# The first v tile ahead of the q and k norm sums, which a square of ones spreads in PSUM

## The edit

The scratch rows in DRAM (`scr_r`, its semaphore `s_rr`, `sk_row`) are gone. The first v tile is issued ahead of the sums. For the first 1024 tokens a 128x128 square of ones sums and spreads in one matmul, into banks 4 to 7, and ScalarE writes Ln and Exp straight into `rqb` and `rkb`. The other 1024 tokens are summed into one row each (banks 0 to 3), kept in SBUF, and spread after the last v tile; that spreading waits for the evictions of banks 4 to 7 where it waited for all evictions and for ScalarE. The loads of the second half wait for the spreading matmuls where they waited for its copies. The first block of `emit_p5` waits for the evictions of banks 0 to 3 where it waited for all.

```diff
@@ -989,12 +985,11 @@
         def _(sy):
             for s_, n_ in (part1_qw if half == 0 else part2_qw):
                 sy.wait_ge(s_.h, n_)
-            sy.wait_ge(s_rr.h, s_rr.n)
             if (half, fc - 2) in pf_free:
                 sy.wait_ge(s_ve.h, pf_free[(half, fc - 2)])
             elif half == 1:
-                sy.wait_ge(s_ve.h, chain_ve[0])
-                sy.wait_ge(s_ev.h, rqb_ready[0])
+                sy.wait_ge(s_ve.h, pf_free[(0, ND - 2 + fc)])
+                sy.wait_ge(s_pe.h, bcast_pe[0])
             c0 = half * HALF
             s_pf[buf].inc(sy.dma_start(
                 out=kpf[buf][:], in_=qkv_dram[DM + fc * 128:DM + (fc + 1) * 128,
@@ -1111,46 +1106,85 @@
         chain_ve[0] = m_d3[1]
         yT_fc_ve[half].append(m_d7[1])
 
-    def emit_bcast(half):
-        @blk.sync
-        def _(sy):
-            sy.wait_ge(s_rr.h, s_rr.n)
-            flat0 = scr_r[0].rearrange("a b -> (a b)").unsqueeze(0)
-            flat1 = scr_r[1].rearrange("a b -> (a b)").unsqueeze(0)
-            sy.dma_start(out=rqh_row[:], in_=flat0[:, half * HALF:(half + 1) * HALF])\
-                .then_inc(s_x.h, 16)
-            s_x.n += 16
-            sy.dma_start(out=rkh_row[:], in_=flat1[:, half * HALF:(half + 1) * HALF])\
-                .then_inc(s_x.h, 16)
-            s_x.n += 16
-        xl = s_x.n
-
+    s_gsum = S_("gsum")
+    s_gact = S_("gact")
+    bcast_pe = [0]
+
+    def emit_norm_sums(acc_ready, k_banks_free, v_banks_free):
         @blk.tensor
         def _(t):
-            t.wait_ge(s_x.h, xl)
-            t.wait_ge(s_ve.h, chain_ve[0])
-            t.wait_ge(s_ev.h, s_ev.n)
-            t.wait_ge(s_ev2.h, s_ev2.n)
-            t.wait_ge(s_se.h, s_se.n)
+            t.wait_ge(s_ve.h, acc_ready)
+            for s_, n_ in k_banks_free:
+                t.wait_ge(s_.h, n_)
+            for w_, acc in ((0, accq), (1, acck)):
+                for ni in range(2):
+                    ins = t.matmul(pb[4 + 2 * w_ + ni][:], ones_col[:, 0:1].to_broadcast([128, 128]),
+                                   acc[:, ni * 512:(ni + 1) * 512], start=True, stop=True)
+            s_gsum.inc(ins)
+            for s_, n_ in v_banks_free:
+                t.wait_ge(s_.h, n_)
+            for w_, acc in ((0, accq), (1, acck)):
+                for ni in range(2):
+                    ins = t.matmul(pb[2 * w_ + ni][0:1, :], ones_col[:],
+                                   acc[:, HALF + ni * 512:HALF + (ni + 1) * 512],
+                                   start=True, stop=True)
+            s_gsum.inc(ins)
+
+        @blk.scalar
+        def _(e):
+            e.wait_ge(s_gsum.h, 1)
+            for w_, dst in ((0, rqb), (1, rkb)):
+                for ni in range(2):
+                    ins = e.activation(dst[:, ni * 512:(ni + 1) * 512], pb[4 + 2 * w_ + ni][:],
+                                       AF.Ln, bias=ceps[:, 1:2], scale=1.0 / DM)
+            s_gact.inc(ins)
+            e.wait_ge(s_gact.h, 1)
+            e.activation(rkb[:], rkb[:], AF.Exp, scale=-0.5)
+            s_gact.inc(e.activation(rqb[:], rqb[:], AF.Exp, scale=-0.5))
+            e.wait_ge(s_gsum.h, 2)
+            for w_, row in ((0, rqh_row), (1, rkh_row)):
+                for ni in range(2):
+                    ins = e.activation(row[0:1, ni * 512:(ni + 1) * 512], pb[2 * w_ + ni][0:1, :],
+                                       AF.Ln, bias=ceps[0:1, 1:2], scale=1.0 / DM)
+            s_gact.inc(ins)
+            e.wait_ge(s_gact.h, 3)
+            e.activation(rqh_row[:], rqh_row[:], AF.Exp, scale=-0.5)
+            s_gact.inc(e.activation(rkh_row[:], rkh_row[:], AF.Exp, scale=-0.5))
+
+        @blk.vector
+        def _(v):
+            v.wait_ge(s_gsum.h, 2)
+            v.wait_ge(s_gact.h, 2)
+
+        bank_guard[1] = [(s_gact, 1)]
+        bank_guard[0] = bank_guard[0] + [(s_gact, 3)]
+
+    def emit_bcast():
+        free = list(bank_guard[1])
+
+        @blk.tensor
+        def _(t):
+            t.wait_ge(s_gact.h, 4)
+            for s_, n_ in free:
+                t.wait_ge(s_.h, n_)
             for i in range(2):
-                t.matmul(pb[i][:], ones1_f[:], rqh_row[:, i * 512:(i + 1) * 512],
+                t.matmul(pb[4 + i][:], ones1_f[:], rqh_row[:, i * 512:(i + 1) * 512],
                          start=True, stop=True)
             for i in range(2):
-                ins = t.matmul(pb[2 + i][:], ones1_f[:], rkh_row[:, i * 512:(i + 1) * 512],
+                ins = t.matmul(pb[6 + i][:], ones1_f[:], rkh_row[:, i * 512:(i + 1) * 512],
                                start=True, stop=True)
             s_pe.inc(ins)
+        bcast_pe[0] = s_pe.n
 
         @blk.vector
         def _(v):
-            v.wait_ge(s_pe.h, s_pe.n)
-            v.tensor_copy(rqb[:, 0:512], pb[0][:])
-            v.tensor_copy(rqb[:, 512:1024], pb[1][:])
-            v.tensor_copy(rkb[:, 0:512], pb[2][:])
-            ins = v.tensor_copy(rkb[:, 512:1024], pb[3][:])
+            v.wait_ge(s_pe.h, bcast_pe[0])
+            v.tensor_copy(rqb[:, 0:512], pb[4][:])
+            v.tensor_copy(rqb[:, 512:1024], pb[5][:])
+            v.tensor_copy(rkb[:, 0:512], pb[6][:])
+            ins = v.tensor_copy(rkb[:, 512:1024], pb[7][:])
             s_ev.inc(ins)
             v.wait_ge(s_ev.h, s_ev.n)
-        bank_guard[0] = [(s_ev, s_ev.n)]
-        rqb_ready[0] = s_ev.n
 
     def emit_qkv_attn():
         wsets["C"]["pre"] = [(s_atp, 2 * NT), (s_atp, 2 * NT)]
@@ -1291,45 +1325,6 @@
             qkv_chunk(idx, jc, acck[:])
             idx += 1
 
-        @blk.tensor
-        def _(t):
-            t.wait_ge(s_ve.h, s_ve.n)
-            t.wait_ge(s_ev.h, s_ev.n)
-            t.wait_ge(s_ev2.h, s_ev2.n)
-            t.wait_ge(s_se.h, s_se.n)
-            for w_, acc in ((0, accq), (1, acck)):
-                for ni in range(4):
-                    ins = t.matmul(pb[w_ * 4 + ni][0:1, :], ones_col[:],
-                                   acc[:, ni * 512:(ni + 1) * 512],
-                                   start=True, stop=True)
-                    s_pe.inc(ins)
-
-        @blk.scalar
-        def _(e):
-            e.wait_ge(s_pe.h, s_pe.n)
-            for w_, row in ((0, sq_t), (1, sk_row)):
-                for ni in range(4):
-                    ins = e.activation(row[0:1, ni * 512:(ni + 1) * 512],
-                                       pb[w_ * 4 + ni][0:1, :],
-                                       AF.Ln, bias=ceps[0:1, 1:2], scale=1.0 / DM)
-                    if w_ == 1 and ni == 3:
-                        s_se.inc(ins)
-            e.wait_ge(s_se.h, s_se.n)
-            e.activation(sq_t[0:1, 0:DM], sq_t[0:1, 0:DM], AF.Exp, scale=-0.5)
-            sedge(e, e.activation(sk_row[0:1, 0:DM], sk_row[0:1, 0:DM], AF.Exp,
-                                  scale=-0.5))
-        se_t = s_se.n
-
-        @blk.sync
-        def _(sy):
-            sy.wait_ge(s_se.h, se_t)
-            sy.dma_start(out=scr_r[0].rearrange("b c -> (b c)").unsqueeze(0),
-                         in_=sq_t[0:1, 0:DM]).then_inc(s_rr.h, 16)
-            s_rr.n += 16
-            ins = sy.dma_start(out=scr_r[1].rearrange("b c -> (b c)").unsqueeze(0),
-                               in_=sk_row[0:1, 0:DM])
-            s_rr.inc(ins, 16)
-
         part1_qw.extend((s_, s_.n) for s_ in s_qw)
 
         @blk.vector
@@ -1337,21 +1332,22 @@
             for s_ in s_asto:
                 v.wait_ge(s_.h, 32)
 
-        emit_bcast(0)
+        acc_ready = s_ve.n
+        k_banks = list(bank_guard[1])
         a3_loads(0, 0)
         for fc in range(ND):
-            i = idx
-            jc = 2 * ND + fc
             if fc + 1 < ND:
                 a3_loads(0, fc + 1)
-            qkv_chunk(i, jc, None)
+            qkv_chunk(idx, 2 * ND + fc, None)
+            if fc == 0:
+                emit_norm_sums(acc_ready, k_banks, list(bank_guard[0]))
             a3_chain(0, fc, v_in_at2=True)
             idx += 1
         a3_done_ve[0] = s_ve.n
         yT_ready_ve[0] = s_ve.n
         part2_qw.extend((s_, s_.n) for s_ in s_qw)
 
-        emit_bcast(1)
+        emit_bcast()
         a3_loads(1, 0)
 
     def emit_a3h1_hook(mi):
@@ -1414,7 +1410,10 @@
                         @blk.tensor
                         def _(t):
                             t.wait_ge(ld_s.h, ld_t)
-                            if half == 0 and sg == 0 and mi < 2:
+                            if half == 0 and sg == 0 and mi == 0:
+                                for s_, n_ in bank_guard[0]:
+                                    t.wait_ge(s_.h, n_)
+                            if half == 0 and sg == 0 and mi == 1:
                                 t.wait_ge(s_ev.h, p5_entry_ev)
                                 t.wait_ge(s_ev2.h, p5_entry_ev2)
                             first_tile = half == 0 and sg == 0 and mi == 0 and gi == 0
```

(4 more changed lines are left out.)

## The computation

```python
qkv = _rms(x) @ w_qkv.T
q, k, v = jnp.split(qkv, 3, axis=-1)
q = _rms(q)                      # x * rsqrt(mean(x * x, axis=-1) + EPS)
k = _rms(k)
w = jnp.exp(k)
kv_cum = jnp.cumsum(w * v, axis=1)
w_cum = jnp.cumsum(w, axis=1)
y = jax.nn.sigmoid(q) * (kv_cum / (w_cum + 1e-06))
uv = y @ w_swiglu.T
u, g = jnp.split(uv, 2, axis=-1)
return x + u * jax.nn.silu(g) @ w_out.T
```

## The kernel as it stood

| what | value |
|---|---|
| median of 3 runs | 5665.93 us (5652.18 to 6243.53) |
| the profiled execution's own time | 5651.97 us |
| its span, slowest core (cores 5611.8 to 5650.4) | 5650.4 us |
| TensorE busy | 4842.5 us (86%) |
| VectorE busy | 1353.6 us (24%) |
| ScalarE busy | 1116.6 us (20%) |
| GpSimd busy | 985.1 us (17%) |
| chain that ended last, by engine | PE 57%, DMA 29%, issue 4%, DVE 4%, ACT 3% |

### Profiler output for the unedited kernel

How to read it: one execution, slowest core, us unless ns; L and a number is a source line. 1 busy time by engine, 2 the same in 40 slices (tenths; PEclk the granted TensorE clock), 3 DMA queues, 4 the chain that set the end, 5 groups by cost and what they waited for, 6 DMA issues and landing times.

```text
span 5650.4 us, 59636 instructions; the slowest of 8 cores (5611.8 to 5650.4 us)
## 1 busy us (share of the span) xinstructions
PE 4842.5 (86%) x23292; PEld 2220.4 (39%) x23292; DVE 1353.6 (24%) x2153; ACT 1116.6 (20%) x1356; POOL 985.1 (17%) x1194
## 2 busy tenths in 40 slices
PE   2488877589989688999999999999999999369999
PEld 1233333234434233444444444434444444234444
DVE  3311111343338774101011010110111101431111
ACT  3100000342249773010110101101011010310000
POOL 0123332100000001112111121111211211024433
PEclk9889988789989899999999999999999999579999
DMA  9868779644435698769688696786977869967775
GB/s 256 196 127 163 147 150 166 176 168 112 119 100 145 140 183 140 117 112 131 110 123 117 112 120 111 116 120 108 129 116 120 122 111 129 282 215 203 188 207 145
DMA packets 215823, 826.50 MB, mean 146 GB/s; under 512 B 58606, under 2 KB 58862, under 8 KB 179706
## 3 DMA queue, kind: packets, MB, share of 16 engines
q0 software_dynamic: 175216, 619.99, 62.9%
q1 hardware_dynamic: 35724, 169.14, 9.3%
q10 hardware_dynamic: 4608, 33.56, 1.5%
HBM read 1702.26 MB, written 326.12 MB: 359 GB/s over the span
## 4 chain that ended last, share of the span: by engine, by line
PE 57%; DMA 29%; issue 4%; DVE 4%; ACT 3%; another core or an unknown queue 1%; POOL 0%; DVEq 0%; POOLq 0%; SPq 0%; ACTq 0%
PE pb L1431 21%; PE pb L562 15%; PE pb L1498 11%; DMA wst<-wgT_blk 8%; PE pb L1207 7%; DMA xs<-tmpout 6%; DMA wexp<-wexp_d,widx 5%; DMA lnd<-lnc 3%; DMA wob<-wout_blk 3%; DMA wst<-wuT_blk 1%; DMA wexp<-wexp_bf,widx 1%; PE pb L537 1%; PE pb L565 1%; PE pb L907 1%
## 5 line engine op out<-in xcount | busy, mean ns | idle before, releaser
L1431 PE MATMUL pb<-yT,wst 128*128 128x512 bf16 x8192 | 1807.2, 382 | 101.0 <-DMA wst<-wgT_blk 64.1
L562 PE MATMUL pb<-wexp,xgT 128*128 128x512 bf16 x4992 | 1206.6, 398 | 170.3 <-DMA wexp<-wexp_d,widx 150.5
L1431 PEld LDWEIGHTS pb<-yT,wst 128*128 128x128 bf16 x8192 | 796.4, 98 | 1112.0 <-issue 187.6
L1498 PE MATMUL pb<-wob,h_sg 128*128 128x512 bf16 x4096 | 920.1, 388 | 95.1 <-DVE tmpout L1516 54.1
L562 PEld LDWEIGHTS pb<-wexp,xgT 128*128 128x128 bf16 x4992 | 501.3, 102 | 808.7 <-issue 323.6
L1498 PEld LDWEIGHTS pb<-wob,h_sg 128*128 128x128 bf16 x4096 | 407.1, 100 | 608.1 <-issue 149.7
L1207 PE MATMUL pb<-lnT,wst 128*128 128x512 bf16 x2816 | 613.2, 381 | 8.3 <-DVE rkb L1149 2.7
L1448 ACT ACT_TABLE_LOAD x128 | 164.2, 1283 | 2273.9 <-PE pb L1431 2273.8
L1456 DVE TENSOR_TENSOR h_sg<-pb,silu_t 128x512 bf16<-128x512 f32 x128 | 88.5, 692 | 1537.3 <-ACT silu_t L1449 1537.3
L1207 PEld LDWEIGHTS pb<-lnT,wst 128*128 128x128 bf16 x2816 | 276.1, 98 | 346.4 <-issue 18.0
L488 ACT ACTIVATE ysb<-pb,gateb 128x512 f32<-128x512 f32 x156 | 107.3, 688 | 1425.5 <-PE pb L565 1396.7
(11 more groups left out here) (189 smaller groups left out, 2653.5 us busy)
## 6 DMA issues: line engine op xcount, KB each, us to landing
wst<-wuT_blk POOLq DMA_DIRECT2D x128, 512.0 KB, 5.7
wexp_bf<-wexp_d POOLq DMA_DIRECT2D x128, 512.0 KB, 7.9
wst<-wgT_blk POOLq DMA_DIRECT2D x128, 512.0 KB, 6.5
wob<-wout_blk POOLq DMA_DIRECT2D x32, 2048.0 KB, 19.4
xs<-tmpout POOLq DMA_DIRECT2D x256, 256.0 KB, 6.7
qkvd<-qkvsb SPq DMA_DIRECT2D x30, 1024.0 KB, 7.5
wst<-wqkvT_p POOLq DMA_DIRECT2D x44, 512.0 KB, 7.5
xst<-x SPq DMA_DIRECT2D x16, 1024.0 KB, 46.0
```

Source lines behind the costliest of these rows:

```text
L562: t.matmul(bank[:], xgT[b % 2][:, dt * 128:(dt + 1) * 128], wexp[side][:, ot * 8192 + dt * 512:ot * 8192 + (dt + 1) * 512], start=(dt == 0 ...
L1431: ins = t.matmul(pb[banks[ni]][:], wst[(wsets["C"]["i"] - 1) % 2][:, dt * 128:(dt + 1) * 128], yT[:, dt * S + half * HALF + ni * 512: dt * ...
L1498: ins = t.matmul(pb[6 + tc % 2][:], h_sg[:, dffc * HALF + tc * 128: dffc * HALF + tc * 128 + 128], wob[(wsets["D"]["i"] - 1) % 2][:, dffc ...
```

## On the chip

The kernel now needs 0.68% less time.

| what | before | after |
|---|---|---|
| the profiled execution's own time | 5651.97 us | 5620.35 us |
| its span, slowest core | 5650.4 us | 5618.8 us |
| mean span of the 8 cores | 5629.8 us | 5586.3 us |
| TensorE busy (share of the span) | 4842.5 us (86%) | 4827.3 us (86%) |
| VectorE, ScalarE busy | 1353.6, 1116.6 us | 1350.0, 1116.8 us |

The kernel became faster by 0.7%: a ratio of 0.9932 with a 95% interval of 0.9902 to 0.9961, about 38 us of 5660, between 22 and 55. (The plain medians, 5663.66 and 6060.58 us, don't answer this, since in some executions of both kernels the cores of one die ran at a lowered TensorE clock; the ratio leaves those out and compares 5620.35 and 5621.78 us with 5652.18, 5661.39 and 5665.93 us.) By engine sums hardly anything moved; the change acts mostly on waits.

The account below looks back on a forecast made before the run. Two joins around the half-0 chains were taken to bound the stage; 25 us at the first plus 13 at the second made 38 us (0.7%), from 5659 to a predicted 5622 us, range 5600 to 5646.

Parts of the forecast that it names:

- two joins in series: Stage around the half-0 chains: two joins bound it, 25 us gained at the first and 13 at the second, 38 us in all.
- The first join's gain: Last k tile to first v tile, 40.6 us without projection on TensorE: about 25 us comes through to half 0's end.
- The change puts the first v tile into that gap and drops the DRAM trips.: First join: v tile of about 14 us fills TensorE's 40.6 us without projection, 1603.5 to 1644.1 us; DRAM trips go.
- the wait of 14.0 us: First join: TensorE's wait of 14.0 us, put down to the rows' way through DRAM.
- About 25 us comes through: First join: first chain's multiply about 31 us earlier, less about 6 us for ScalarE finishing the second half's rows first.
- the work in 128 partitions: Strongest way to a slower time: longer ScalarE work delays chains, up-projection's start takes back the gain; about 5675 us together.
- ScalarE, which paces the chains.: Half-0 chains between the joins: ScalarE sets the pace, busy 188.91 of 200 us against TensorE's 188.54.
- That wait is mostly hidden work: Second join: TensorE's wait of 26.5 us for the chains' last ScalarE work is mostly hidden work, not the gain.
- about 13 us goes: Second join: of 19.6 us of spreading, copies and loads in series, some 6 us stays exposed, about 13 goes.
- Nothing behind looks able to give it back.: After the stage: the up-projection is only shifted, so the 38 us (0.7%) should remain.

## Review

### Why the prediction was right

The prediction was 5622 us; the change gives 0.9932 of the time before, and its profiled execution took 5620.35 us. The direction held, and so did the account of two joins in series. The first join's gain was put 5 to 6 us too small, and the part of the change that is worth most was not named. That the time came out within 2 us is in part luck: the stage gave 44 us where 38 were put, and the slowest cores of the two profiled executions are only 32 us apart.

**The main cause.** The time from the first projection matmul to the first up-projection matmul fell from 695.3 to 651.1 us (median of 8 cores), and kernels with parts of the change divide these 44 us:

| what is in the kernel | stage, us | step, us |
|---|---|---|
| kernel before | 695.3 | |
| square of ones, rows without DRAM | 670.0 | 25.3 |
| and the first v tile ahead of the sums | 664.8 | 5.2 |
| and the second join's new waits (the kernel after) | 651.1 | 13.7 |

The steps depend on the order in which they are taken. With the v tile put ahead first, on the kernel before, the stage is 683.7 us, so the order gives 11.6 and the square, put in behind it, 18.9. Either way the largest part is the sum that spreads itself. It takes four things out of a series on which the first chain waited: half of the sums, the Ln and Exp of the second half, the trip through DRAM, and the separate spreading with its copies. By one core's traces of the kernel before and the kernel with the square alone, the sums became 3.2 us shorter, the stretch of Ln, Exp and DRAM behind them 10.3, the spreading and its copies, 9.9 us, fell away, and the v tile behind it all became 2.7 us shorter. Of these only the trip was taken away by itself: the stage was then 689.8 us, a gain of 5.5.

**"The change puts the first v tile into that gap and drops the DRAM trips."** Both act, but neither is the largest part. The prediction put the wait of 14.0 us down to the rows' way through DRAM; with the trip alone away this wait was still 10.2 us long, for ScalarE's Ln and Exp. Its sum didn't use the 14.0: ahead of the first multiply it counted only sums, Ln and Exp behind the v tile, and so held the gain of the square without naming it.

**"About 25 us comes through" at the first join.** Right in kind, too small by 5 to 6. By the two traces of one core (core 5), the first chain's multiply came 34.9 us earlier relative to the last k tile (58.3 us after it before, 23.4 after); the prediction had 31. The first sums took 3.45 us where 4.5 was put, and Ln and Exp of the first half 5.8 where 8 was put. The rows of the second half then held ScalarE for 4.5 us where 6 was put. So the chain's ScalarE part came 31.5 us earlier (59.06 to 27.52), and the last half-0 chain ended 30.6 us earlier relative to the last k tile. The mis-sized term is ScalarE's Ln and Exp: 10.3 us where 14 was put. How the prediction came to 14 it doesn't say. In the trace one table load of 1.28 us served all of them. The Trainium skill, "ScalarE: Activation LUTs", section "Table sets: the hidden batching unit", has Ln followed by Exp as one load, and the trace agrees: the next load after the one at 1593.60 us comes at 1603.80, with all Ln and Exp of both halves between. Nor did the work in 128 partitions, which the prediction feared, take longer: two Ln of 128x512 took 1.27 us, two of one row of 512 took 1.23.

**"ScalarE, which paces the chains."** Shown, though not by the busy times that the prediction gave for it (188.91 and 188.54 of 200 us, nearly equal). With the sums ahead of the v tile, and everything else as changed, the first multiply came 8.6 us later but the chain's ScalarE part only 5.3 us later, and the stage grew by 5.2 us. The same swap of order on the kernel before gained 11.6 us. About half of the difference, 3.4 us, is that ScalarE had no rows left to do there once the multiply could start. The rest, 3.0 us, is by its size what the first v tile lost in the kernel before by its start at a granted clock of 0.50, 16.76 us against 13.8, though no run separates the two; with the square of ones it took no more than 14.0 in either order.

**"That wait is mostly hidden work", "about 13 us goes" at the second join.** Right. TensorE waited 26.5 us there, and putting back the old waits alone cost 13.7 us, with the 26.5 us wait back whole. The rest wasn't the price of these waits: in the kernel after TensorE still waits 16.0 us there, for the eviction of the last v tile. What went is 10.5 us of that wait and 2.9 us of waiting for the copies. The prediction counted otherwise, from the end of the chains' ScalarE work to the landed loads, 19.6 us of which 6 should stay; 7.6 stayed, up to the first multiply of the second half.

**"Nothing behind looks able to give it back."** Not contradicted, but not settled to the last us. The mean span of the cores fell by 43.5 us, close to the stage's 44. From the first up-projection matmul to the last output matmul the cores took 2917.7 us on average before and 2924.0 after. But five kernels with parts of the change gave 2922.0 to 2936.8 us for nearly the same code, in no order of stage length (2932.7 with a stage of 689.8 us, 2922.0 with 656.3), so 6 us lie within what executions differ by. They are also the work of one core: on core 5 this stretch grew from 2918.5 to 2964.8 us, while on the other seven it changed by -14 to +14 us, 0.6 on average. Core 5's up-projection matmuls waited 121.0 us in all against 89.5 before, mostly for weights. That core set the span of 5618.8 us, so the slowest core shows 32 us of a gain that is 44 in the stage. Whether the earlier start has a part in such waits was not tried.

### What to carry to other kernels

A wait of the profile is a label on its last event, not a price: 14.0 us "for the DMA" held 3.8 us of DRAM, and 26.5 us "for ScalarE" were worth 13.7. Price it by what stands in series behind and ahead of it, and by the engine that paces the next stage: an earlier start counts only from where that engine starts earlier. What a part is worth depends on what stands beside it: the order of v tile and sums gave 11.6 us alone and 5.2 beside the square of ones. And where a short change hides in a long kernel whose cores differ by tens of us, measure it between two instructions of the same core; here that told 5 us apart where the whole time has an interval of 33.

### What the runs showed of the hardware

A square of ones cost TensorE no more than a column of ones. In the timeline of the kernel after, four float32 matmul records took the same time with 128 columns of weights (L1121) as with one (L1128), so the spreading over partitions came free with the sum:

```profile
1591.64 1.88 PE L1121 MATMUL pb<-acck,ones_col 128*128 128x512 f32 x4
...
1593.45 1.88 PE L1128 MATMUL pb<-accq,ones_col 128*1 128x512 f32 x4
```

And the idle time at this join was paid for twice. In the kernel before, after two waits of TensorE of 7.3 and 14.0 us, the windows around the spreading and over the start of the first v tile show a granted clock of 0.50 (the lower level, 1.2 GHz). The tile took 16.76 us, where the tile hidden in the gap took 13.8 at a granted clock of 1.00.

```profile
1625.00:1645.00 20.00, 8.04 (x11) 2.84 (x12) 2.48 (x4) 4.98 (x5) 0.00 (x0) 0.50 0.31 106
1644.20:1649.00 4.80, 4.80 (x12) 1.64 (x12) 0.00 (x0) 0.00 (x0) 0.00 (x0) 0.50 0.02 3
```
